# Second experts of a four-part transformer kernel: a first tile table from five chunks' counts, a second one inside the loop, and the last three chunks' routing between the tiles

## The chip, the cores and the metric

The kernel runs on one core of a Trainium2 chip. The engines named are TensorE (PE, with PEld for its weight loads), VectorE (DVE), ScalarE (ACT), GpSimd (POOL) and SyncE (SP), which only issues transfers here. The metric is the device time of one execution in microseconds; lower is better. The kernel before took 1541.22 us in the median of three runs, from 1536.68 to 1544.96.

## The reference

Four parts follow each other on x of shape (4, 1024, 128), each added to x: attention 0, eight experts with one expert for each row, attention 1 (38 fixed offsets), and eight experts with two for each row. Only the last part is touched:

```
xn   = layernorm(layernorm(x)) * ln_gamma + ln_beta     (the second norm stands in the part itself)
abel = gelu(xn @ abel_w + abel_b)
topw, topi = top_k(xn @ moe_gate_w + moe_gate_b, 2);  topw = softmax(topw)
moe  = sum over the two experts e of topw_e * (gelu(xn @ ew1[e] + eb1[e]) @ ew2[e] + eb2[e])
moe  = moe @ expm(gens[0]) @ expm(gens[1]) @ expm(gens[2])
gate = sigmoid([abel, moe] @ gc_w + gc_b)
x    = x' + abel * (1 - gate) + moe * gate
```

The reference computes all experts for all rows. The kernel computes each row only for its two experts.

## The kernel before, in words

The 4096 rows of x lie in SBUF as 32 blocks of 128 rows. Each engine runs its own in-order program. The four parts are separated by barriers (L911). Inside a part one list of work items is written out by hand (`order`), every engine walks that same list, takes the items that concern it, and waits on semaphores. So where an item stands in the list fixes what is ahead of it in the queue of every engine that has a share in it. Items that need a PSUM bank get the next slot of a ring: ring S has three slots of 1024 columns, ring A two of 512.

**Routing of the second experts.** It goes by chunks of 512 rows, numbered 0 to 7. For a chunk: `q1` (DVE, statistics), `p1` (POOL, 1/sqrt), `q2` (DVE, applies the norm and takes new statistics), `p2` (POOL), `q3` (DVE, applies the second norm), `copy` (ACT), `nT` (PE turns the rows, ACT scales them), `lg1` (PE, logits), `top` (DVE, the best two experts), `rank` (PE, counts per expert), `pos` (DVE, the place of each row, and the running count `base`), and eight `send` items (POOL, L1469): each scatters 128 rows of 144 floats to the DRAM array xq, where each expert has a region of its own. The chunks 0 to 3, and 4 up to its first send, are routed inside the second attention; chunk 5 has got there as far as `copy`.

**The second experts' part, before** (`Ffn1.order`, L1961 on). First the rest of the routing: the sends of chunk 4 (seven are left), `nT` to the sends of chunk 5, and everything for chunks 6 and 7, with five `ab` items between them (`ab`: the dense product xn @ abel_w of one chunk, its bias on DVE at L2190, the gelu on ACT). Then `tiles` (DVE, `expert_tiles`, L1142): from the counts it computes, for each of 71 tiles of 128 rows, its first row in xq and its expert. SP writes eight pad blocks behind the last row of each expert (L2041), waits for all sends and for the table, and then loads the tiles (L2051) into six buffers. Four `fold` items (PE, 24 products; ACT copies them) multiply the second expert matrices by the matrix exponential; PE waits there for three weight loads that SP issues at the start of the part.

**The loop** runs over the tiles. For step t: `turn1` t (PE turns the tile; DVE loads the expert number and copies that expert's first matrix and bias to `wq`, L2197), `up1` t-2 (PE two products, ACT gelu, DVE copies the row numbers, L2203), `down1` t-4 (PE, DVE adds the bias, L2209, POOL scatters the result to the DRAM array yq, L2246), and at odd t up to 63 `pre` (DVE, L2213 and L2214). The load of tile t waits until tile t-6 has been turned and its row numbers copied. The result buffers are five, so the bias addition of tile n waits for the scatter of tile n-5 to have landed. After the loop, eight blocks are loaded from yq, combined and written out.

The first experts (39 tiles, the second part of the kernel) already work in two steps: `tiles0` part 0 gives the first 17 tiles from the counts of three batches, part 1 the rest, and SP's pad writes stand between loads 16 and 17.

Of the kernel before, what the change touches and what calls it, by code (L numbers as in the profile page):

```python
# [732 lines left out]
def attn0_vector(p, k, f0, dve, ve):  # L733
# [4 lines left out]
    for w in k.items:  # L738
# [29 lines left out]
        elif w.kind == "tiles0":  # L768
# [4 lines left out]
            tiles0(p, dve, ve, f0, 0)  # L773
# [167 lines left out]
class Ffn0:  # L941
    loads = ("thr", "upto", "tix", "t128", "pads")

    def __init__(self, p, st, route):
# [15 lines left out]
        self.cnt, self.nt, self.left, self.cs, self.jump, self.upto17, self.done, self.done128 = (within(p.mid, at, 8) for at in rest)  # L960
# [181 lines left out]
def expert_tiles(dve, ve, k, base, first, tix, ne):  # L1142

    sm = k.small
    by_e = lambda t: t[:].rearrange("p (e k) -> p e k", e=8)
    by_t = lambda t: t[:].rearrange("p (t e) -> p t e", e=7)
    dve.then(ve.tensor_tensor(k.cnt[:], base[:], first[:], ALU.subtract))
    dve.then(ve.tensor_tensor(by_e(k.more), k.cnt[:, :, None].broadcast_to([128, 8, 32]), by_e(sm["thr"]), ALU.is_gt))
    dve.then(ve.tensor_reduce(k.nt[:], by_e(k.more), AX.X, ALU.add))
    ve.tensor_scalar(k.jump[:], k.nt[:], -128.0, float(CAP), ALU.mult, ALU.add)  # L1150
    dve.then(ve.tensor_tensor(by_e(k.upn), k.nt[:, None, :].broadcast_to([128, 8, 8]), by_e(sm["upto"]), ALU.mult))
    dve.then(ve.tensor_reduce(k.cs[:], by_e(k.upn), AX.X, ALU.add))
    ve.tensor_scalar(k.gone[:], sm["t128"][:], 1.0 / 128, k.cs[:, 7:8], ALU.mult, ALU.is_ge)
    dve.then(ve.tensor_tensor(by_t(k.past), by_t(sm[tix]), k.cs[:, None, 0:7].broadcast_to([128, ne, 7]), ALU.is_ge))
    ve.tensor_reduce(k.et[:], by_t(k.past), AX.X, ALU.add)
    dve.then(ve.tensor_tensor(by_t(k.hop), by_t(k.past), k.jump[:, None, 0:7].broadcast_to([128, ne, 7]), ALU.mult))
    dve.then(ve.tensor_reduce(k.row[:], by_t(k.hop), AX.X, ALU.add))
    dve.then(ve.tensor_tensor(k.row[:], k.row[:], sm["t128"][:], ALU.add))
    dve.then(ve.scalar_tensor_tensor(k.over[:], k.row[:], -8.0 * CAP, k.gone[:], ALU.add, ALU.mult))
    dve.then(ve.tensor_tensor(k.row[:], k.row[:], k.over[:], ALU.subtract))  # L1160
    ve.tensor_copy(k.rowi[:], k.row[:])
    return ve.tensor_copy(k.eti[:], k.et[:])


def tiles0(p, dve, ve, k, part):

    sm, base, first = k.small, k.route.small["base"], k.route.small["first"]
    by_e = lambda t: t[:].rearrange("p (e k) -> p e k", e=8)
    lo, n = (FULL0, NE - FULL0) if part else (0, FULL0)
# [3 lines left out]
    dve.then(ve.tensor_tensor(by_e(k.more), k.cnt[:, :, None].broadcast_to([128, 8, 32]), sm["thr"].rearrange("p (e k) -> p e k", e=8), ALU.is_gt))  # L1173
# [6 lines left out]
    dve.then(ve.tensor_tensor(by_e(k.upn), left[:, None, :].broadcast_to([128, 8, 8]), sm["upto"].rearrange("p (e k) -> p e k", e=8), ALU.mult))  # L1180
# [3 lines left out]
    dve.then(ve.tensor_tensor(by_t(k.past), by_t(sm["tix"]), k.cs[:, None, 0:7].broadcast_to([128, n, 7]), ALU.is_ge))  # L1184
# [10 lines left out]
    ve.tensor_copy(k.eti[:, to], k.et[:, to]).then_inc(p.sem("v_row0").h, 1)  # L1195
    if not part:
        dve.then(ve.tensor_scalar(k.upto17[:], k.cs[:], float(FULL0), None, ALU.min))
        ve.tensor_copy(k.done[:, 0:1], k.upto17[:, 0:1])
# [4 lines left out]
def ffn0_vector(p, k, one, dve, ve):
    S, A, x = p.S, p.A, p.x
    for w in k.items:
# [12 lines left out]
        elif w.kind == "tiles0":  # L1218
# [710 lines left out]
class Ffn1:  # L1929
    def __init__(self, p, st, route, ahead):  # L1930
# [13 lines left out]
        self.cnt, self.nt, self.cs, self.jump = (sb(n, [128, 8]) for n in ("cnt", "nt1", "cs1", "jump"))  # L1944
        self.more, self.upn = sb("more1", [128, 256]), sb("upn1", [128, 64])
# [15 lines left out]
    def order(self, o, S, A):  # L1961
# [511 lines left out]
```

## Time and profile before

| what | value |
|---|---|
| median of three runs | 1541.22 us (1536.68 to 1544.96) |
| the profiled execution's own time | 1534.28 us |
| its span, first to last instruction | 1532.2 us |
| busy share: PE, DVE, ACT, POOL | 83%, 76%, 49%, 47% |
| mean granted clock of TensorE | 0.893 of full speed |
| second experts' part | about 1339 to 1532 us |

Times in the rows are microseconds from the start of the span. The second experts' part is the last eighth of the kernel: routing until about 1387, the loop until about 1501, the end until 1532. An engine's busy share over the whole kernel says little about this part, so the rows are taken from it alone, apart from one group from the first experts, which have the two-step table already.

### The profile page before, as it was taken

How to read it: one execution, taken by the hardware profiler on the slowest of the kernel's cores; microseconds unless marked ns; L12 is line 12 of the kernel's file. 1: busy time of each engine (PE TensorE's matmuls, PEld its weight loads, DVE VectorE, ACT ScalarE, POOL GpSimd, SP SyncE). 2: the span in 40 equal slices, each digit the busy share in tenths (PEclk: the TensorE clock that was granted, in tenths of full speed). 3: DMA queues.
4: the chain of work that ended last, by engine and by line, in shares of the span. 5: the costliest groups of instructions: out<-in, count | busy, mean ns of one | idle time of the engine just before them, and what ended most of it. 6: DMA issues, size and time to landing. Idle time of an engine off the chain costs nothing.

```text
span 1532.2 us, 37817 instructions
## 1 busy us (share of the span) xinstructions
PE 1267.5 (83%) x13524; PEld 866.5 (57%) x13524; DVE 1165.9 (76%) x3833; ACT 749.5 (49%) x1523; POOL 716.9 (47%) x1043
## 2 busy tenths in 40 slices
PE   4599889988898988999887899868998898766980
PEld 2354544545454444554444899747777676665770
DVE  5588697896888878989765665557999988873556
ACT  1145555554565545555555465235554343224773
POOL 3023232233332332333223544468887898574664
PEclk9689999999999989999999899968887777567995
DMA  4755717557165572564760211021121112032335
GB/s 117 106 95 91 113 27 111 78 91 119 27 102 88 82 119 31 90 112 64 119 210 25 87 53 36 14 65 45 45 60 45 37 52 72 25 131 71 98 95 171
DMA packets 73882, 123.21 MB, mean 80 GB/s; under 512 B 17535, under 2 KB 46084, under 8 KB 72801
## 3 DMA queue, kind: packets, MB, share of 16 engines
q1 hardware_dynamic: 64472, 105.26, 36.3%
q0 software_dynamic: 7616, 13.59, 2.7%
q10 hardware_dynamic: 1608, 1.95, 0.7%
q8 instruction: 109, 1.79, 0.5%
q14 instruction: 77, 0.62, 0.1%
HBM read 30.40 MB, written 17.60 MB: 31 GB/s over the span
## 4 chain that ended last, share of the span: by engine, by line
PE 36%; DVE 31%; POOL 11%; issue 11%; DMA 4%; ACT 4%; DVEq 1%; SPq 1%; POOLq 0%; ACTq 0%
DVE first L833 5%; PE A L632 5%; PE S L615 4%; PE S L1100 4%; PE S L604 4%; DVE S L836 4%; POOL xq L1469 3%; DMA Qp<-mT 3%; DVE tA L812 2%; PE A L1107 2%; DVE tB L813 2%; PE A L2109 2%; PE S L1660 2%; POOL big L895 2%; PE S L596 1%
## 5 line engine op out<-in xcount | busy, mean ns | idle before, releaser
L717 ACT ACTIVATE P<-S 128x512 f32<-128x512 f32 (+3 forms) x768 | 333.2, 490 | 286.1 <-PE S L615 281.8
L907 POOL TENSOR_SCALAR_AFFINE_SELECT P<-P 128x256 f32<-128x256 f32 (+1 forms) x256 | 117.4, 463 | 390.1 <-ACT P L717 389.9
L615 PE MATMUL S<-Qp,Kp 121*128 121x512 f32 (+3 forms) x768 | 253.7, 395 | 37.1 <-DMA Qp<-mT 11.7
L604 PE MATMUL S<-Kp,Qp 120*128 120x512 f32 (+3 forms) x768 | 253.9, 400 | 32.9 <-DMA Kp<-big 16.1
L836 DVE CUSTOM_DVE_ANT_0 S<-S,later 128x512 f32<-128x512 f32 (+3 forms) x512 | 239.1, 513 | 45.2 <-PE S L604 44.1
L604 PEld LDWEIGHTS S<-Kp,Qp 120*128 120x128 f32 x768 | 135.3, 198 | 167.3 <-issue 73.0
L615 PEld LDWEIGHTS S<-Qp,Kp 121*128 121x128 f32 x768 | 140.5, 194 | 113.4 <-issue 24.1
L833 DVE TENSOR_REDUCE first<-S 128x1 f32<-128x512 f32 x256 | 164.4, 683 | 48.6 <-PE S L604 48.3
L632 PE MATMUL A<-P,V 128*9 128x512 f32 (+3 forms) x1536 | 176.1, 507 | 5.3 <-POOL P L907 5.2
L2246 POOL DMA_INDIRECT yq<-yq,id x71 | 69.8, 983 | 45.9 <-DVE yq L2209 21.6
L1893 POOL TENSOR_TENSOR prod<-mid,kT 128x128 f32<-128x128 f32 x160 | 74.2, 497 | 27.9 <-ACT mid L1728 21.9
L895 POOL TENSOR_TENSOR big<-tA,big 128x1024 fp32r<-128x1024 f32 x28 | 66.3, 2369 | 43.5 <-ACT big L679 43.5
L1469 POOL DMA_INDIRECT xq<-n,posu x64 | 67.7, 1057 | 39.9 <-DVE posu L1453 20.6
L1660 PE MATMUL S<-kT,Qm 32*32 32x64 f32 x4096 | 61.3, 237 | 28.2 <-DVE sc L1821 14.6
L1100 PE MATMUL S<-xgT,we 128*128 128x128 f32 x624 | 80.0, 284 | 2.9 <-ACT we L1123 2.2
L1100 PEld LDWEIGHTS S<-xgT,we 128*128 128x128 f32 x624 | 76.6, 200 | 3.5 <-issue 2.4
L1660 PEld LDWEIGHTS S<-kT,Qm 32*32 32x32 f32 x4096 | 48.5, 111 | 42.5 <-DVE sc L1821 20.4
L836 DVE DVE_READ_ACCUMULATOR2_ANT mx<- 128x1 f32 x512 | 71.4, 139 | 0.0
L1303 POOL DMA_INDIRECT ys<-yo,id x39 | 38.4, 984 | 67.5 <-DVE yo L1274 66.2
L1265 DVE SCALAR_TENSOR_TENSOR uu<-th,S 128x512 f32<-128x512 f32 x39 | 26.8, 688 | 46.5 <-ACT th L1135 46.4
L1776 ACT ACTIVATE big<-S 128x1024 f32<-128x1024 f32 x32 | 32.8, 1024 | 53.5 <-PE S L1677 53.3
L2197 DVE COPY wq<-e 128x258 f32 x71 | 22.4, 315 | 44.2 <-ACT hq L2147 28.8
(356 smaller groups left out, 2680.4 us busy)
## 6 DMA issues: line engine op xcount, KB each, us to landing
Qp<-big SPq DMA_DIRECT2D x63, 256.0 KB
Kp<-big SPq DMA_DIRECT2D x62, 256.0 KB
Qp<-big SPq DMA_DIRECT2D x63, 128.0 KB
Kp<-big SPq DMA_DIRECT2D x62, 128.0 KB
xq<-xq SPq DMA_DIRECT2D x71, 72.0 KB
yb<-yq SPq DMA_DIRECT2D x8, 528.0 KB, 7.0
big<-in_w SPq DMA_DIRECT2D x4, 1024.0 KB, 9.4
big<-vt SPq DMA_DIRECT2D x32, 128.0 KB
```

The costliest lines, as they stand in the source:

```text
L604: te.matmul(S[s][:, 512 * h:512 * h + n], Q[0:120, h, 128 * qt:128 * qt + 128], K[0:120, h, 512 * part:512 * part + n], start=True, stop=T ...
L615: te.matmul(S[s][:, 512 * h + c:512 * h + 512], K[0:121, h, 128 * kb:128 * kb + 128], Q[0:121, h, 512 * qh + c:512 * qh + 512], start=True ...
L632: ins = te.matmul(A[oa][o:o + 9, c:512], k.V[u // 8 % 2][:, kb, 2 * (u % 8) + h, :], k.P[(e.n - 1) % NP0][:, h, c:512], start=kb < 2, stop ...
L717: se.activation(k.P[(w.n - 1) % NP0][:, h, c:512], S[s][:, 512 * h + c:512 * h + 512], ACT.Exp, scale=SCALE0).then_inc(p.done("st").h, 1)
L833: ve.tensor_reduce(k.first[:, h, qt - 4:qt - 3], S[s][:, 512 * h:512 * h + 512], AX.X, ALU.max).then_inc(p.done("mx").h, 1)
L836: ins = ve.tensor_tensor_reduce(out=of, in0=of, in1=k.later[:, 512 - n:512], scale=1.0, scalar=-3e38, op0=ALU.add, op1=ALU.max, accum_out= ...
L895: ge.tensor_tensor(k.RH[name][:, 1 - high, :, c], k.tA[:], k.RH[name][:, high, :, c].bitcast(F32), ALU.subtract).then_inc(p.sem("g_rope_l" ...
L907: ge.affine_select(P[:, :, start:c + 128], P[:, :, start:c + 128], [[0, 2], [1, wide]], ALU.is_ge, 0.0, base=start - c, channel_multiplier ...
L1100: ins = te.matmul(S[s][:, c:c + 128], k.we[t % NW][:, c:c + 128], k.xgT[t % NH][:], start=True, stop=True)
L1469: ge.indirect_dma_start(r.xq, bass.IndirectOffsetOnAxis(r.posu[q][:, h, i:i + 1], 0), r.n2[q][h][:, i, :], None).then_inc(p.sem(f"d_xq{q}" ...
L1660: ins = te.matmul(C[32 * q:32 * q + 32, 64 * h:64 * h + 64], k.Qm[c % 2][rows, j, 128 * i + 32 * q:128 * i + 32 * q + 32], k.kT[c % 2][row ...
L1893: ins = ge.tensor_tensor(prod[:, n, :], q, kT[:, at:at + 128], ALU.mult)
```

## The change

`tiles0` and `expert_tiles` become one function, `two_tables`, used by both expert parts. For the second experts `KNOWN1 = 5` chunks are known when the part starts and `FULL1 = ceil((5*2*128*4 - 8*127)/128) = 33` tiles can surely be filled from them. The part now starts with `tiles` 0 (33 tiles), the remaining sends of chunk 4, and parts of chunks 5 and 6; the four `fold` items now stand ahead of `rank` and `pos` of chunk 5 and of `q2`, `p2`, `q3`, `copy` of chunk 6. The loop then starts. Between its steps stand the rest of the routing of chunks 6 and 7 (table `beside`), one send a step (24 of chunks 5 to 7, from step 1 on), all eight `ab` items (steps 0, 4, 12, 20, 28, 36, 44, 52; before, steps 8 and 16 and the others ahead of the loop) and `tiles` 1 with the second table (38 tiles) at step 14. SP waits only for five chunks' sends and the first table, loads tiles 0 to 26, then writes the eight pad blocks, loads tiles 27 to 32, waits for all sends, the pads and the second table, and loads the rest. DVE and PE get one wait each that is met early (`d_f1e`, `v_row`).

```diff
@@ class Ffn1, order
-        c = NC1 - 4
-        send(c, 2)
-        routing(c + 2, "q1", "p1")
-        routing(c + 1, "nT", "lg1")
...
-        routing(c + 3, "rank", "pos")
-        o.add("tiles")
-        send(c + 2, 8)
-        send(c + 3, 8)
-        o.add("ab", 4, ring="S")
+        a, b, c = KNOWN1, KNOWN1 + 1, KNOWN1 + 2
+        beside = {1: (a, "send"), 2: (b, "nT", "lg1"), 3: (b, "top"), 4: (c, "q1", "p1"), 5: (b, "rank", "pos"), 6: (c, "q2", "p2"), 8: (c, "q3", "copy"),
+                  10: (c, "nT", "lg1"), 11: (c, "top"), 13: (c, "rank", "pos")}
+        o.add("tiles", 0)
+        send(a - 1, 4)
+        routing(a, "nT", "lg1")
+        routing(b, "q1", "p1")
+        routing(a, "top")
+        send(a - 1, 8)
         for f in range(4):
             o.add("fold", f, ring="S")
-        o.add("ab", 5, ring="S")
+        routing(a, "rank", "pos")
+        routing(b, "q2", "p2", "q3", "copy")
+        sends = [(n // 8 + a, n % 8 + 1) for n in range(8 * (NC1 - a))]
         for t in range(NE1 + 4):
-            if t in (8, 16):
-                o.add("ab", 5 + t // 8, ring="S")
+            if t % 8 == 4 or t == 0:
+                if (t + 4) // 8 < NC1:
+                    o.add("ab", (t + 4) // 8, ring="S")
+            if t in beside:
+                routing(beside[t][0], *[kind for kind in beside[t][1:] if kind != "send"])
+            if t == 14:
+                o.add("tiles", 1)
             if t < NE1:
                 o.add("turn1", t, ring="S")
             if 0 <= t - 2 < NE1:
                 o.add("up1", t - 2, ring="S")
+            if t and sends:
+                send(*sends.pop(0))
@@ ffn1_sync
-    sp.wait_ge(p.sem("v_end"), 1)
-    for e in range(8):
...
-    sp.wait_ge(p.sem("d_pad"), 16 * 9)
...
-    sp.wait_ge(p.sem("v_row"), 1)
-    for t in range(NE1):
...
+    sent(KNOWN1)
+    sp.wait_ge(p.sem("v_row"), 1)
+    for t in range(FULL1 - NX1):
+        load(t)
+    sp.wait_ge(p.sem("v_end"), 1)
     for e in range(8):
         end = ye.value_load(k.endi[0:1, e:e + 1], min_val=0, max_val=8 * CAP - 128)
         ye.dma_start(k.xq[bass.ds(end, 128), :], k.small["pads"][:]).then_inc(p.sem("d_pad").h, 16)
+    for t in range(FULL1 - NX1, FULL1):
+        load(t)
+    sp.wait_ge(p.sem("d_pad"), 16 * 9)
+    sent(NC1)
+    sp.wait_ge(p.sem("v_row"), 2)
+    for t in range(FULL1, NE1):
+        load(t)
@@ ffn1_tensor, "down1"
+            pe.wait_ge(p.sem("v_row"), 1 if t < FULL1 else 2)
@@ ffn1_vector
+        elif w.kind == "tiles" and not w.at[0]:
+            two_tables(dve, ve, k, sm["base"], sm["first"], "tix1", NE1, FULL1, 0, p.sem("v_row"))
+            dve.wait_ge(p.sem("v_row"), 1)
         elif w.kind == "tiles":
             ve.tensor_copy(k.endi[:], sm["base"][:]).then_inc(p.sem("v_end").h, 1)
-            expert_tiles(dve, ve, k, sm["base"], sm["first"], "tix1", NE1).then_inc(p.sem("v_row").h, 1)
-            dve.wait_ge(p.sem("v_row"), 1)
+            two_tables(dve, ve, k, sm["base"], sm["first"], "tix1", NE1, FULL1, 1, p.sem("v_row"))
+            dve.wait_ge(p.sem("v_row"), 2)
@@ ffn1_vector, "turn1"
+            dve.wait_ge(p.sem("d_f1e"), 16 * 3)
             ve.tensor_copy(k.w[t % 4][:], k.e1[:, bass.ds(expert[t] * 258, 258)]).then_inc(p.sem("v_w").h, 1)
```

For the first experts the merged function does what `tiles0` did.

## Rows read from the trace of the kernel before

**Rows 1.** Windows: busy us and instructions of each engine, granted clock, DMA share, GB/s.

```profile
1339.00:1366.00 27.00, 17.11 (x84) 14.90 (x84) 20.30 (x132) 6.66 (x9) 20.99 (x24) 0.50 0.41 142
...
1387.60:1397.70 10.10, 6.70 (x28) 6.00 (x29) 1.93 (x11) 4.50 (x13) 0.00 (x0) 0.50 0.22 59
1397.70:1434.00 36.30, 32.37 (x233) 28.00 (x233) 20.24 (x110) 26.45 (x76) 23.43 (x24) 1.00 0.33 90
```

**Rows 2.** Timeline (start, us, engine, line, work, idle before): sends and first load.

```profile
1339.31 0.96 POOL L1469 DMA_INDIRECT xq<-n,posu  x1 [5.14 <-DVEq L915]
...
1358.73 1.27 POOL L1469 DMA_INDIRECT xq<-n,posu  x1 [0.30 <-issue]
...
1384.55 0.96 POOL L1469 DMA_INDIRECT xq<-n,posu  x1 [0.30 <-issue]
1387.68 11.26 SPq L2051 DMA_DIRECT2D xq<-xq  x10
```

**Rows 3.** Timeline, POOL: result scatters of tiles 0, 25 and 70.

```profile
1397.75 0.99 POOL L2246 DMA_INDIRECT yq<-yq,id  x1 [12.24 <-DVE yq L2209]
...
1436.15 0.98 POOL L2246 DMA_INDIRECT yq<-yq,id  x1 [0.30 <-issue]
...
1500.26 0.98 POOL L2246 DMA_INDIRECT yq<-yq,id  x1 [0.31 <-issue]
```

**Rows 4.** Timeline, DVE: two weight copies, two tiles apart, and the last.

```profile
1406.94 0.30 DVE L2197 COPY wq<-e 128x258 f32 x1 [0.78 <-ACT hq L2147]
...
1409.71 0.30 DVE L2197 COPY wq<-e 128x258 f32 x1 [0.78 <-ACT hq L2147]
...
1493.50 0.30 DVE L2197 COPY wq<-e 128x258 f32 x1 [0.47 <-issue]
```

**Rows 5.** Timeline, DVE: routing steps q2, top, ab, q3, pos.

```profile
1353.27 1.18 DVE L1396 TENSOR_SCALAR n<-x,mv,rs 128x128 f32<-128x128 f32 x4 [1.03 <-POOL rs L1462]
...
1355.68 0.16 DVE L1429 TENSOR_TENSOR lg<-A,mb 128x32 f32<-128x32 f32 x1
...
1357.74 0.68 DVE L2190 TENSOR_TENSOR big<-S,abr 128x512 f32<-128x512 f32 x1
...
1358.34 0.23 DVE L1424 COPY n<-idt 128x4 f32<-128x4 f32 x2
...
1359.08 1.11 DVE L1396 TENSOR_SCALAR n<-n,mv,rs 128x128 f32<-128x128 f32 x4
...
1366.99 0.19 DVE L1447 TENSOR_TENSOR pa<-A,base 128x32 f32<-128x32 f32 x1
...
1367.93 0.17 DVE L1453 CAST posu<-posf 128x8 uint32<-128x8 f32 x1
```

**Rows 6.** Timeline, PE: turning and logits of chunk 7, fold, up products at both clocks.

```profile
1360.34 1.09 PE L194 MATMUL S<-ident,n 128*128 128x128 f32 x4 [2.01 <-DVE n L1396]
...
1362.39 1.84 PE L1359 MATMUL A<-mw,nT 128*128 128x8 f32 x8 [0.96 <-ACT nT L1381]
...
1368.66 3.77 PE L2090 MATMUL S<-Rg,e2T 128*128 128x129 f32 x24
...
1394.31 1.18 PE L2102 MATMUL S<-xqT,wq 128*128 128x128 f32 x4
...
1398.17 0.61 PE L2102 MATMUL S<-xqT,wq 128*128 128x128 f32 x4
```

**Rows 7.** Timeline, SP: the last weight load of the part is issued.

```profile
1340.90 0.47 SPq L2035 DMA_DIRECT2D e<-in_e  x1
```

**Rows 8.** DMA issues from 1338 to 1344: KB each, us to landing.

```profile
e<-in_e SPq DMA_DIRECT2D x1, 1032.0 KB, 8.2
```

**Rows 9.** Timeline, first experts: second table's first and last step on DVE, the pads on SP.

```profile
865.60 0.16 DVE L1172 SCALAR_TENSOR_TENSOR mid<-base,first 128x8 f32<-128x8 f32 x1
...
870.15 0.45 DVE L1195 CAST mid<-mid 128x22 uint32<-128x22 f32 x1
...
882.70 8.60 SPq L1045 DMA_DIRECT2D xs<-low  x8
```

More of the change, by code:

```diff
@@ L959, in __init__ @@
         rest = iter(range(0, 64, 8))
-        self.cnt, self.nt, self.left, self.cs, self.jump, self.upto17, self.done, self.done128 = (within(p.mid, at, 8) for at in rest)
+        self.cnt, self.nt, self.left, self.cs, self.jump, self.ahead, self.done, self.done128 = (within(p.mid, at, 8) for at in rest)
         self.more, self.upn = within(p.mid, 64, 256), within(p.mid, 320, 64)
@@ L1139, in flat, with two_tables @@
     return t[:].rearrange("p n d -> p (n d)")
-def expert_tiles(dve, ve, k, base, first, tix, ne):
+def two_tables(dve, ve, k, base, first, tix, ne, full, part, signal):
     sm = k.small
     by_e = lambda t: t[:].rearrange("p (e k) -> p e k", e=8)
[L1146 to L1169, printed above, removed]
+    lo, n = (full, ne - full) if part else (0, full)
     to = slice(lo, lo + n)
@@ L1179, in tiles0 @@
     left = k.left if part else k.nt
[L1180 removed]
+    dve.then(ve.tensor_tensor(by_e(k.upn), left[:, None, :].broadcast_to([128, 8, 8]), sm["upto"][:].rearrange("p (e k) -> p e k", e=8), ALU.mult))
     dve.then(ve.tensor_reduce(k.cs[:], by_e(k.upn), AX.X, ALU.add))
@@ L1944, in __init__ @@
         self.cnt, self.nt, self.cs, self.jump = (sb(n, [128, 8]) for n in ("cnt", "nt1", "cs1", "jump"))
+        self.left, self.ahead, self.done, self.done128 = (sb(n, [128, 8]) for n in ("left1", "upto1f", "done1", "done128f"))
         self.more, self.upn = sb("more1", [128, 256]), sb("upn1", [128, 64])
@@ L2037, in ffn1_sync, with load @@
     ye.dma_start(k.xq[8 * CAP:8 * CAP + 128, :], k.small["pads"][:]).then_inc(p.sem("d_pad").h, 16)
-    sp.wait_ge(p.sem("v_end"), 1)
-    for e in range(8):
-        end = ye.value_load(k.endi[0:1, e:e + 1], min_val=0, max_val=8 * CAP - 128)
-        ye.dma_start(k.xq[bass.ds(end, 128), :], k.small["pads"][:]).then_inc(p.sem("d_pad").h, 16)
-    sp.wait_ge(p.sem("d_pad"), 16 * 9)
-    for q in range(NQ1):
-        sp.wait_ge(p.sem(f"d_xq{q}"), 16 * 2 * G * len(range(q, NC1, NQ1)))
-    sp.wait_ge(p.sem("v_row"), 1)
-    for t in range(NE1):
+    def load(t):
         if t >= NX1:
@@ L2129, in ffn1_scalar @@
                           S[s][:].rearrange("p (h n) -> p h n", h=2)[:, :, 0:387], ACT.Copy).then_inc(p.done("fold").h, 1)
-        elif w.kind == "tiles":
+        elif w.kind == "tiles" and w.at[0]:
             act.wait_ge(p.sem("v_gap"), NC1)
```

46 lines of the change are left out of this document (16 added, 30 removed).

## The prediction

> **What bounds the kernel now.** I read the windows first, then the timeline of the second experts' part, then the groups of instructions by line. Everything before 1339 us is untouched, so the clock of the old trace serves for both kernels.
>
> From 1339 to 1387 the part routes. POOL is the busy one (21.0 of 27 us in the first window, [rows 1]): a send takes 0.96 us and 0.30 between two, 1.26 us each, and the last starts at 1384.55; the first tile's load is issued 3.1 us after it, at 1387.68 [rows 2]. TensorE runs at 0.50 of full speed there, the 1.2 GHz level; in the loop it is at 1.00, 2.4 GHz, after some 8 us of unbroken work at the start [rows 1].
>
> In the loop the first result leaves at 1397.75, tile 25's at 1436.15, tile 70's at 1500.26 [rows 3]: 45 tiles in 64.1 us, 1.42 each. DVE's weight copies of two tiles that are two steps apart start 2.77 us apart [rows 4], so DVE's queue (expert number, copies, bias, every second step the `pre`) gives a beat of 1.385 us: it is the loop's bound, with PE close behind (32.4 of 36.3 us busy, [rows 1]). POOL needs only one scatter a tile, 0.98 and 0.30 between, 1.28. The last weight copy to the last scatter is 6.8 us [rows 3, 4].
>
> **The change, part by part.**
>
> *Earlier start.* The first load now waits for seven sends of chunk 4 and the first table. Three sends run from 1339.3 to 1343 [rows 2]. DVE makes the table: the first experts' second one takes 4.7 us for 22 tiles [rows 9]; 33 tiles in place of 22 widen four steps a little, estimate 4.9, so it ends about 1344.6. `q1` of chunk 6 follows: `q2` is 2.4 us, of which 1.18 is its apply [rows 5], so `q1` is the other 1.2. POOL's `p1` must run before the last four sends; For `p1` I take 1.3: DVE stands idle 1.03 us for it before the apply [rows 5], and POOL may have begun earlier (bounds 1.0 and 2.0). So they run 1347.3 to 1352.3, the last starting at 1351.2. First load at 1351.2 + 3.1 = 1354.3, against 1387.7: 33.4 us earlier.
>
> *What the front of the loop waits for.* The four folds now stand before `rank` and `pos` of chunk 5. PE has to wait for the weights: the last is issued at 1340.9 [rows 7] and lands 8.2 us later [rows 8], at 1349.1. Two folds are 24 instructions in 3.77 us at the low clock [rows 6], so four are 7.5 and end at 1356.6 (the bound below is half, if the clock has risen: 1353). Then `rank` 0.5, `pos` 1.1, `q2` 2.4, `p2` 1.3, `q3` 1.85 (1358.34 to 1360.19) [rows 5] end at 1364.0. The first `ab` (0.7, [rows 5]) and the expert number's load put DVE's first weight copy at 1365.4. PE's and POOL's share in these steps leaves the end open from 1362 (folds at the high clock) to 1367. In the old loop I let the beat start with the first load, 1387.7. So of the 33.4 us about 22 are left when the beats begin.
>
> *Work moved into the loop, on its bounding queue.* DVE now does between steps: `top` twice at 2.1 (1355.68 to 1357.74), `pos` twice at 1.1, `q1` 1.2, `q2` 2.4, `q3` 1.85 [rows 5], the second table 4.7 [rows 9] plus 0.5 for 38 tiles: 17.0 us. Of the eight `ab`, seven come after the first copy: 7 x 0.7 = 4.9. Together 22. Where nothing waits, the last scatter is at 1365.4 + 70 x 1.385 + 22 + 6.8 = 1491.2, while it is 1500.26 now. The old loop by the same sum, with its two `ab`, is 1387.7 + 97.0 + 1.4 + 6.8 = 1492.9, so it loses 7.4 us to stalls (the low clock of its first tiles, waits for loads). Even a new loop that loses nothing gains only 9 us, and one that loses as much as the old is at 1498.6, 1.7 us faster. All that decides are the stalls that the mixture adds.
>
> *New stalls.* (a) Step 10 has `nT` and `lg1` of chunk 7 in front of PE's tile work: 1360.34 to 1364.23, 3.9 us [rows 6], and the bias addition of that step stands behind. The same chain stood ahead of `top` before. I take 4 (bounds 0 and 5). The first `ab` at step 4 behind PE's two up products: 1.5 (0 to 3). (b) Steps 15 to 24 put a send and a scatter on POOL, 1.26 + 1.28 = 2.54 us, against DVE's 1.385. By DVE's sum, step 14 ends at 1365.4 + 15 x 1.385 + 17.0 + 1.4 + the 4 and 1.5 of (a) = 1410.1. POOL then starts scatter n at 1410.5 + 2.54 (n - 10), the twentieth at 1436. DVE may run five tiles ahead, since its bias addition waits for the scatter five back to land (2.3 us, taken from the last send's start to the issue of the first load, less 0.8 for SP): tile 25 at 1438.3 at the earliest, against 1436.15 now [rows 3]. The buffers so eat most of the 11.6 us that ten steps are too long. (c) SP writes the eight pads between loads 26 and 27; on the first experts that takes 8.6 us [rows 9]. Load 26 goes out at about 1424, load 27 then at 1433, its tile is turned at 1435.5, when POOL's pace would have had it at 1433 (its bias addition at step 27 is tile 23's, with scatter 18 landed). Tile 25's bias comes two steps later, 2.8 us, and its scatter some 1.5 after that: 1440, from 1437 if the pads are hidden to 1445 if POOL doesn't pace. (b) and (c) run beside each other, so they are one term of this length and not two.
>
> *After tile 25.* The 45 tiles as before, 64.1 us, plus `ab` 5, 6 and 7 at steps 36, 44, 52, which stood earlier: 3 x 0.7 on DVE, 0.8 with PE's share, 2.4. The last scatter is at 1440 + 64.1 + 2.4 = 1506.5. The end from there is untouched. The waits `d_f1e` and `v_row` on DVE and PE cost nothing: the weights are there at 1349, the second table is done fifteen steps before its first tile.
>
> The sum: 1506.5 - 1500.3 = +6.2 us, a span of 1538.4 and, with the 2.1 us around it, 1540.5 for the profiled execution's 1534.28. That execution is 7 us under the median of 1541.22, so the predicted median is 1541.22 + 6.2 = 1547.4. Within 0.5%, 7.7 us, a measurement of this kernel can't tell a difference from none.
>
> One rule weighs on POOL's term. A send that runs while DVE applies a norm takes 1.27 us in place of 0.96 [rows 2, 5]: 0.31 more. The Trainium skill (SBUF — State Buffer, section "SBUF: two separate sides") says that DVE, in some forms of its instructions, and GpSimd take the shared port pair by an exclusive lock, and the other fully blocks. By the row the 24 sends cost up to 7 us more in the loop, where nearly every one has a DVE copy beside it; by the rule each could lose a whole DVE instruction. The scatters of the loop, 0.98 beside the same copies [rows 3], speak for little, so the sum takes nothing.
>
> **The rivals.**
>
> *1. Only DVE's queue counts* (for the other side: faster). The stalls of (a) to (c) fall into one another, and the folds run at the high clock, so that the first copy is at 1362. Then 1362 + 97 + 22 + 6.8 + 4 = 1491.8, 8.5 us under now: 1532.7. For it: POOL in all has 102 transfers of 1.27 = 130 us from 1339.3, end at 1473 with its four `p` steps. Against it: POOL is idle from 1352.3 to the end of `q2` at 1361, again until `p1` of chunk 7 at step 4 (some 8 us), and the five buffers don't hold ten steps of 1.15 us excess. It decides if tile 25's scatter comes before 1430. With half of that, 1538. Chance 0.25, half of it below 1533.5.
>
> *2. POOL and PE slow in steps 3 to 24* (slower). Sends at 1.27 + 0.30 instead of 1.26: 20 x 0.31 = 6 us. And PE at 1.2 GHz while its tiles come singly: an up product is 1.18 in place of 0.61 [rows 6], a tile some 1 us more, of which DVE's own pauses hide all but 0.3 on 15 steps, 4.5. Together 1547.4 + 10.5 = 1558. It decides where sends in the loop average over 1.2 us. Chance 0.2.
>
> *3. The pads in full* (slower). If POOL doesn't pace steps 23 to 27, the 9 us between loads 26 and 27 less the 2.8 that six loaded buffers cover come on top: +4, 1551. Chance 0.1.
>
> **How the numbers follow.** Likeliest 0.45, 1547.4, its own range 1541 to 1554: 0.28 of it within 0.5%, 0.17 above 1548.9. Rival 1 gives 0.12 faster and 0.13 same, rival 2 0.19 slower and 0.01 same, rival 3 0.06 slower and 0.04 same. Sum: faster 0.12, same 0.46, slower 0.42. The range goes from rival 1's lower half to just beyond rival 2: 1533 to 1561.
>
> **What would show it.** First load near 1354; DVE's first `wq` copy near 1365, later than that load by 11 us with PE waiting at the fold until 1349; POOL idle twice between 1352 and 1374; step 14 over at 1410; weight copies 2.5 us apart from there to step 24, a bias addition waiting for a scatter; a gap of some 9 us on SP between loads 26 and 27; from tile 30 on 1.42 us a tile; last scatter at 1506. It is wrong if tile 25's scatter is before 1433 (the routing hides beside the tiles) or after 1447 (the loop is held by sends or by the low clock), or if the rows after tile 30 run at another pace.

## The result, and the profile after

The changed kernel took 1548.61 us in the median of 15 runs (1541.1 to 1552.21), the kernel before 1534.63 (15 runs, 1528.84 to 1544.96). The ratio is 1.0075, with a 95% interval of 1.0055 to 1.0095: 11.5 us slower (the two medians are 14.0 apart). The forecast was +6.2 us, with 0.46 on no difference that can be told and 0.42 on slower; slower is what came. Below, microseconds between versions are taken from the ratios or from counts in single traces; each ratio is to the runs of the kernel before that were recorded with it.

The profiled execution took 1549.08 us (span 1547.3). What lies ahead of the part is the same in both kernels, yet the part starts at 1342.85 after and 1339.06 before; the unchanged kernel, profiled a second time, started it at 1344.94. So in what follows times inside the part are counted from its first weight load, written "+". Two executions of the unchanged kernel agree in such counts to about 2 us at the last scatter (+161.2 and +159.2).

SP of the changed kernel (start, us, queue, line, work). The first row is the part's first weight load, from which is counted; the others answer [rows 2, 9].

```profile
1342.85 0.33 SPq L2000 DMA_DIRECT2D e2T<-in_e2T  x1
...
1357.88 70.73 SPq L2011 DMA_DIRECT2D xq<-xq  x27
1429.39 8.22 SPq L2024 DMA_DIRECT2D xq<-pads  x8
1438.46 66.74 SPq L2011 DMA_DIRECT2D xq<-xq  x44
```

SP loads the first tile at +15.0 where it was +48.6, and eight pads keep SP from load 27 for 9.1 us.

Windows of the changed kernel (start:end, us, busy us and instructions of PE, PEld, DVE, ACT, POOL, then granted clock, DMA share, GB/s), against [rows 1]:

```profile
1339.00:1366.00 27.00, 14.56 (x87) 13.48 (x86) 12.48 (x73) 4.04 (x5) 9.11 (x11) 0.63 0.39 136
1366.00:1387.00 21.00, 13.76 (x75) 12.76 (x75) 13.57 (x78) 10.53 (x25) 8.75 (x11) 0.62 0.12 36
1387.00:1410.00 23.00, 17.12 (x100) 14.84 (x100) 13.62 (x76) 10.15 (x29) 16.77 (x17) 0.78 0.25 76
1410.00:1440.00 30.00, 16.84 (x106) 15.00 (x106) 14.36 (x73) 12.00 (x34) 20.26 (x22) 0.83 0.31 94
1440.00:1470.00 30.00, 26.51 (x185) 23.52 (x186) 15.29 (x79) 18.77 (x53) 19.16 (x20) 0.94 0.32 89
1435.00:1440.00 5.00, 0.00 (x0) 0.00 (x0) 0.65 (x3) 0.00 (x0) 3.78 (x5) 0.66 0.40 125
```

In the first window, which holds 3.8 us less of the part, POOL fell from 20.99 busy us to 9.11 and DVE from 20.30 to 12.48: the part opens with engines that wait for each other. In the mixed steps (second to fourth window) no column is full, but the busy time leaves out the 0.30 us ahead of each transfer on POOL and the time ahead of each weight copy on DVE. With 22 x 0.30 added, POOL's 20.26 us of the fourth window are 26.9 of 30, and the old loop, for which DVE's queue was read as the bound, had DVE busy for 20.24 us of 36.3 [rows 1]. TensorE's clock, as a mean over each window, is 0.62 to 0.83 there, so part of each ran at 1.2 GHz and part at 2.4, where the old loop had 1.00. In the last row PE does nothing at all for 5 us.

POOL of the changed kernel, against [rows 2, 3]. The bracket is the idle time ahead and what ended it.

```profile
1364.86 0.19 POOL L1438 TENSOR_SCALAR rs<-mv 128x4 f32<-128x4 f32 x1 [9.14 <-DVE mv L1367]
...
1380.12 0.20 POOL L1438 TENSOR_SCALAR rs<-mv 128x4 f32<-128x4 f32 x1 [10.16 <-DVE mv L1367]
...
1415.16 0.99 POOL L2231 DMA_INDIRECT yq<-yq,id  x1 [3.64 <-DVE yq L2194]
...
1438.28 0.99 POOL L2231 DMA_INDIRECT yq<-yq,id  x1 [0.30 <-issue]
1439.57 0.96 POOL L1446 DMA_INDIRECT xq<-n,posu  x1 [0.31 <-issue]
1440.84 0.99 POOL L2231 DMA_INDIRECT yq<-yq,id  x1 [0.30 <-issue]
...
1446.51 0.98 POOL L2231 DMA_INDIRECT yq<-yq,id  x1 [0.83 <-DVE yq L2194]
1448.53 0.98 POOL L2231 DMA_INDIRECT yq<-yq,id  x1 [1.04 <-DVE yq L2194]
...
1515.48 0.98 POOL L2231 DMA_INDIRECT yq<-yq,id  x1 [0.30 <-issue]
```

POOL first idles 9 us ahead of chunk 6's `p2` and 10 us ahead of chunk 7's `p1`. Scatter 10 leaves at 1415.16. From there one scatter and one send take 2.57 us a step until scatter 20 at 1440.84, then tiles 24 and 25 come late from DVE.

Where the time went, in all runs: the scatter of tile n in us from the first weight load. The runs are described below; `routing_first` to `table_inside` are built on the order of the kernel before.

| run | first `wq` copy | 0 | 10 | 20 | 25 | 70 | ratio to before, 95% |
|---|---|---|---|---|---|---|---|
| before | 40.6 | 58.7 | 74.7 | 90.3 | 97.1 | 161.2 | |
| before_again | 40.6 | 58.2 | 73.6 | 89.1 | 95.9 | 159.2 | |
| after | 25.8 | 40.2 | 72.3 | 98.0 | 105.7 | 172.6 | 1.0075 (1.0055 to 1.0095) |
| pads_spread | 25.4 | 39.8 | 70.1 | 95.9 | 102.4 | 168.7 | 1.0084 (1.0054 to 1.0114) |
| send5_early | 25.9 | 46.0 | 83.0 | 98.4 | 114.6 | 181.7 | 1.0145 (1.0115 to 1.0175) |
| send5_pads | 24.9 | 45.0 | 81.9 | 97.4 | 105.2 | 174.2 | 1.0113 (1.0083 to 1.0142) |
| send5_step6 | 25.3 | 38.5 | 72.1 | 94.2 | 100.7 | 168.8 | 1.0047 (1.0028 to 1.0065) |
| fold_late | 21.6 | 33.3 | 65.2 | 90.9 | 98.5 | 165.6 | 1.0042 (1.0025 to 1.0058) |
| routing_first | 41.5 | 47.8 | 65.8 | 80.5 | 88.4 | 155.9 | 1.0004 (0.9986 to 1.0022) |
| early_loads | 43.0 | 49.1 | 67.1 | 80.6 | 88.1 | 150.4 | 0.9927 (0.9906 to 0.9948) |
| extra_sends | 43.0 | 49.1 | 74.8 | 100.4 | 106.9 | 169.3 | 1.0046 (1.0028 to 1.0063) |
| mix_one | 32.5 | 39.5 | 72.0 | 95.3 | 101.7 | 165.9 | 1.0027 (1.0009 to 1.0046) |
| early_folds | 38.3 | 45.4 | 63.5 | 76.9 | 84.5 | 147.4 | 0.9895 (0.9873 to 0.9918) |
| table_inside | 37.8 | 48.8 | 67.0 | 87.0 | 93.9 | 157.2 | 0.9965 (0.9943 to 0.9987) |

The change starts the tiles 18.5 us earlier. Ten scatters later 2.4 of it are left, after ten more it is 7.7 behind, and the last scatter is 11.4 behind (13.4 against the second trace of the unchanged kernel), near the measured difference. The early start was real, and scatters 0 to 25 lost it and 8.6 us more.

### The profile page after: what moved, and what is told of

It reads as the page before. It is cut to its first block and busy times, and to the rows that moved or that the text cites. A ratio compares the mean times of both kernels' runs of the same rounds, so it can differ in the third digit from the quotient of the medians.

```text
span 1547.3 us, 37846 instructions
## 1 busy us (share of the span) xinstructions
PE 1267.9 (82%) x13524; PEld 868.3 (56%) x13524; DVE 1166.5 (75%) x3852; ACT 747.7 (48%) x1523; POOL 717.7 (46%) x1043
## 5 line engine op out<-in xcount | busy, mean ns | idle before, releaser
L1637 PE MATMUL S<-kT,Qm 32*32 32x64 f32 x4096 | 60.8, 235 | 27.3 <-DVE sc L1798 11.4
L1446 POOL DMA_INDIRECT xq<-n,posu x64 | 65.8, 1028 | 35.0 <-DVE posu L1430 15.5
L2082 PE MATMUL S<-xqT,wq 128*128 128x128 f32 x284 | 49.7, 303 | 12.9 <-ACT xqT L2119 7.2
```

Of the source, the lines that this page charges most:

```text
L1637: ins = te.matmul(C[32 * q:32 * q + 32, 64 * h:64 * h + 64], k.Qm[c % 2][rows, j, 128 * i + 32 * q:128 * i + 32 * q + 32], k.kT[c % 2][row ...
```

## The experiments

Theory P, at this point: the start is real, but what was put between the steps costs its chains of waits in full at the front (to scatter 10), and POOL's pairs of send and scatter in the middle (10 to 20). Theory L, the rival: POOL's backlog is taken up by the buffers, and the loss comes from late inputs, the pads above all.

### The pads one by one

```diff
-    for t in range(FULL1 - NX1):
+    for t in range(FULL1):
         load(t)
-    sp.wait_ge(p.sem("v_end"), 1)
-    for e in range(8):
...
+        if 20 <= t < 28:
+            sp.wait_ge(p.sem("v_end"), 1)
+            end = ye.value_load(k.endi[0:1, t - 20:t - 19], min_val=0, max_val=8 * CAP - 128)
```

> The changed kernel, with one edit: SP's eight pad writes stand one by one between loads 20 to 27 instead of in a block between loads 26 and 27, where TensorE was idle for 7.9 us until tile 27 had landed. Theory P (POOL's backlog): when that idle time came, POOL still had four or five scatters queued, so up to scatter 25 POOL is the bound and the pads cost only 1.3 us there; but the beat of DVE and TensorE restarts 4 us earlier without them, and POOL catches up afterwards: 3 to 5 us faster than the changed kernel. Rival S (SP's block is the whole loss of steps 20 to 30): 7 to 8 us faster. Rival C (POOL and the clock alone): 0 to 1 us.

The last scatter is 4.0 us earlier, but 2.2 of that are there at scatter 10 already, before any pad is written; that much is the spread between executions. From scatter 20 to 30 the run takes 12.9 us and the changed kernel 15.0: 2.05 us is what the pads en bloc cost. The ratio is no better than the changed kernel's own, so the 3 to 5 us of theory P are not shown for the whole kernel. Two rows of the changed kernel are what goes away:

```profile
1428.91 0.29 DVE L2194 TENSOR_TENSOR yq<-A,big 128x129 f32<-128x129 f32 x1 [0.42 <-DMA yq<-yq,id]
...
1440.39 0.45 PE L2075 MATMUL S<-ident,xq 128*128 128x128 f32 x1 [7.90 <-DMA xq<-xq]
1442.74 0.29 DVE L2194 TENSOR_TENSOR yq<-A,big 128x129 f32<-128x129 f32 x1 [5.56 <-PE A L2090]
```

PE idles 7.9 us for tile 27 and DVE's bias addition 5.56 us behind it; most of both is hidden behind POOL's backlog.

### Chunk 5's sends ahead of the loop

```diff
-        routing(b, "q2", "p2", "q3", "copy")
-        sends = [(n // 8 + a, n % 8 + 1) for n in range(8 * (NC1 - a))]
+        routing(b, "q2", "p2")
+        send(a, 8)
+        routing(b, "q3", "copy")
+        sends = [(n // 8 + a + 1, n % 8 + 1) for n in range(8 * (NC1 - a - 1))]
```

> The changed kernel, with one edit: all eight sends of chunk 5 stand ahead of the loop, behind p2 of chunk 6, where POOL was idle for 10 us; the sends of chunks 6 and 7 move up and end at step 16 instead of 24. Theory P: steps 17 to 24 go at DVE's beat, but the pads then hit in full, and tile 27 can't be there much before 1438 on the trace's clock, against 1440.4: 2 us faster than the changed kernel, 4 at most, and TensorE's wait for tile 27 gets longer than 7.9 us. Rival L (the latencies of the routing chain in steps 2 to 14 are the whole loss): no difference. A rival by which POOL's two transfers a step are all of it: 8 us faster.

> Both edits together: the pads spread over loads 20 to 27 and chunk 5's eight sends ahead of the loop. Theory P: neither the pads nor the two transfers a step are left from step 17 on, so the two gains are more than their sum alone: 9 to 12 us faster than the changed kernel, about level with the kernel before. Rival S: the same as with the spread pads alone, 7 to 8 us. Rival L: 0 to 2 us.

Both missed, by a flaw of the edit: with chunk 5's sends gone, chunk 6's sends start at step 1, ahead of chunk 6's own `pos` at step 5. POOL's queue is in order, so the first of them held `p1` of chunk 7 and the first scatters. POOL of send5_early shows this send and, 29 us on, the same for chunk 7:

```profile
1385.88 0.96 POOL L1446 DMA_INDIRECT xq<-n,posu  x1 [6.00 <-DVE posu L1430]
...
1414.93 0.96 POOL L1446 DMA_INDIRECT xq<-n,posu  x1 [9.89 <-DVE posu L1430]
```

The two runs say what sends placed too early in an in-order queue cost, net of what the edit was to gain (9.1 us at the last scatter with the pads en bloc, 5.5 with them spread), and nothing on POOL's backlog. The mended version starts the remaining sixteen sends at step 6 and has the pads spread:

```diff
-            if t and sends:
+            if t > 5 and sends:
```

> The changed kernel with the pads spread over loads 20 to 27, chunk 5's eight sends ahead of the loop, and the sixteen sends of chunks 6 and 7 beside steps 6 to 21 (in the run send5_early they stood from step 1 on, so that chunk 6's sends blocked POOL until its pos at step 5, and with them p1 of chunk 7 and the first scatters). Theory P: the count from the barrier to the last scatter is 168.7 us with the pads alone; five sends less beside the steps take 5 transfers of 1.27 us off POOL's backlog, of which 3 to 5 us are seen: 164 to 166 us, and scatter 10 is no later than with the pads alone (70.1 us). Rival L (the chains of the routing and DVE's queue in steps 2 to 14 alone): 168 to 169 us.

Scatters 10 to 20 now take 22.0 us and not 25.8, yet scatter 10 is 2.1 later than in pads_spread and the rest 1.9 slower, so the last scatter is where it was (+168.8 against +168.7). Theory P's 164 to 166 was missed, and so was its scatter 10. The medians are alike (1543.89 and 1544.23), and the intervals of the two ratios overlap. Eight sends off the loop are worth nothing that this pair shows; it spoke for L, but the spread between executions is as large as the effect, which is why POOL's part was priced by itself below.

### The folds behind chunk 5's and 6's routing

```diff
-        for f in range(4):
-            o.add("fold", f, ring="S")
         routing(a, "rank", "pos")
         routing(b, "q2", "p2", "q3", "copy")
+        for f in range(4):
+            o.add("fold", f, ring="S")
```

> The changed kernel with one edit: the four folds stand behind rank and pos of chunk 5 and the steps of chunk 6, right ahead of the loop, so that TensorE no longer waits for the weights (until 10 us after the barrier) in front of chunk 5's rank. Theory P: DVE was idle 10 us for that rank, the first weight copy comes 7 to 9 us earlier (17 to 19 us after the barrier against 25.8), but the first up products stand behind the folds, which end at 18 us: the first scatter at 33 to 36 against 40.2, and, as POOL's pairs and the pads follow at the same pace, the last scatter 4 to 6 us earlier: 167 to 169 against 172.6. A rival by which only what comes after step 14 counts: 172 to 173.

The first weight copy came 4.2 us earlier, less than the 7 to 9 expected. Scatter 0 is 6.9 us earlier, as expected, and the lead stays: 7.1 at scatters 10, 20 and 25, 7.0 at the last, more than expected. The ratio fell from 1.0075 to 1.0042; the two intervals just overlap. In the changed kernel's PE and DVE rows the chain is plain:

```profile
1353.01 6.27 PE L2070 MATMUL S<-Rg,e2T 128*128 128x129 f32 x32 [6.21 <-DMA e<-in_e]
...
1361.28 0.19 DVE L1424 TENSOR_TENSOR pa<-A,base 128x32 f32<-128x32 f32 x1 [9.96 <-PE A L1346]
```

PE waits at the fold for the weights and chunk 5's `rank` behind it, so DVE idles 9.96 us. This shift of the start goes through to the end unchanged; nothing in the loop takes it up.

### The unchanged kernel once more

> The kernel before, unchanged, to see by how much two executions of the same program differ in the second experts' part when it is counted from the barrier ahead of it (its first weight load is issued at 1339.1 in the trace shown, 1342.9 in the changed kernel's). Theory P counts 161.2 us from there to the last scatter: within 1 us of that here, while the start of the part may differ by some us. If the count differs by 3 us or more, single traces can't settle terms of that size.

It gave the spread used above: the start of the part moved by 5.9 us, the counts inside it by 2 at most, twice the 1 us expected. So a difference of up to 2 us at one scatter between single traces can't be told from none.

### All routing ahead of the loop

The routing list of the kernel before takes the place of the changed one, with two folds each where `ab` 2 and `ab` 3 stood; `ab` 2 to 7 stand in the loop, the pads behind load 5.

```diff
+        c = NC1 - 4
         o.add("tiles", 0)
+        send(c, 2)
...
+        routing(c + 3, "rank", "pos")
+        o.add("tiles", 1)
+        send(c + 2, 8)
+        sends = [(c + 3, n + 1) for n in range(8)]
```

> The two tables and the early loads stay, but the routing of chunks 5 to 7 stands ahead of the loop as in the kernel before, with two ab and the four folds between it (the other six ab are in the loop), and chunk 7's eight sends beside steps 1 to 8; the pads stand behind the sixth load. What the change overlaps is then only POOL's remaining sends and the load latency, nothing on DVE's or TensorE's queue. Theory P: the loop starts about 1374 to 1378 on the clock of the trace before instead of 1390, no step past the eighth has two POOL transfers, so the last scatter is 10 to 15 us before that of the kernel before: 10 to 15 us faster than the kernel before. Rival L (work beside the loop is hidden where it isn't on a chain, so the mixture is the better place for the routing): slower than the changed kernel, as the loop starts later than its 1369.

Nothing of the routing but chunk 7's eight sends is left in the loop, and the 11.4 us are gone: the mixture was the loss. The 10 to 15 us of gain that theory P expected over the kernel before are missed all the same, with a ratio of 1.0004. At scatter 25 the trace is 8.7 ahead of the kernel before; with `ab` items still among them the last 45 tiles then take 67.5 us, 3.4 more than before. The 5.3 us by which its last scatter is ahead do not show in the ratio; the spread of single traces is part of that.

### The kernel before with the change's early half alone

```diff
         routing(c + 2, "q1", "p1")
+        o.add("tiles", 0)
...
-        o.add("tiles")
+        o.add("tiles", 1)
         send(c + 2, 8)
-        send(c + 3, 8)
+        sends = [(c + 3, n + 1) for n in range(8)]
...
+            if t and sends:
+                send(*sends.pop(0))
```

This is a diff to the kernel before. The tables come from `two_tables`, and SP writes the pads behind load 5 and has the two waits of the changed kernel.

> Only the early loads of the change: the list of the kernel before with all routing, six ab and the folds ahead of the loop, the first table behind q1 of chunk 6, the second at the end of the routing, the pads behind the sixth load, and chunk 7's eight sends beside steps 1 to 8. Theory P: what it pays is the longer tables (4.4 us on DVE, in part hidden), what it gains is TensorE's idle time before the first tile and the wait for the last sends: the first up product 8 to 12 us earlier than in the kernel before, the last scatter at 149 to 153 us after the barrier against 161.2. The theory that work on POOL and DVE is what counts in sum (nothing gained, as 4.4 us of table are added) says 161 to 165.

0.9927: faster than both kernels, and +150.4 lies where it was expected. SP and POOL of this run:

```profile
1361.84 5.86 SPq L2027 DMA_DIRECT2D xq<-xq  x6
1376.82 8.21 SPq L2040 DMA_DIRECT2D xq<-pads  x8
1390.47 1.54 SPq L2027 DMA_DIRECT2D xq<-xq  x2
...
1393.22 0.99 POOL L2247 DMA_INDIRECT yq<-yq,id  x1 [4.88 <-DVE id L2204]
```

Six tiles lie ready long before DVE comes to them, the 8.2 us of pads run while SP has nothing else to do, and the first scatter is at +49.1 where it was +58.7. The changed kernel has the early table and loads as well. All that it does otherwise costs 172.6 - 150.4 = 22.2 us on top: above all the mixture of routing and tiles, but also the places of the folds and the pads.

### The price of a second transfer a step on POOL

```diff
+            if 9 <= t < 25:
+                o.add("extra", t - 9)
```

To early_loads; each `extra` is one scatter on POOL into a scratch tensor, and nothing else.

> early_loads with sixteen further scatters on POOL, one in each of steps 9 to 24, which write chunk 7's rows into a scratch tensor that nobody reads; nothing is added to any other engine. It prices two transfers a step on POOL (2.54 us against DVE's 1.385) by themselves. Theory P (POOL's pairs pace the loop, term (b) of the prediction): 16 x 1.15 = 18 us of excess less what the five result buffers and the loaded tiles hold (6 to 8), last scatter at 158 to 163 us from the barrier against 150.4. Rival L (POOL's backlog is taken up by buffers and by the pauses of the loop): last scatter at 150 to 153.

The last scatter is at +169.3, 18.9 us later, beyond even P's figure: sixteen scatters of 1.28 us are 20.5, and the whole loop won back 1.6. POOL and DVE of this run:

```profile
1420.42 0.96 POOL L2255 DMA_INDIRECT xz<-n,posu  x1 [0.31 <-issue]
1421.69 0.99 POOL L2251 DMA_INDIRECT yq<-yq,id  x1 [0.30 <-DVE id L2208]
1423.00 0.96 POOL L2255 DMA_INDIRECT xz<-n,posu  x1 [0.31 <-DVE id L2208]
1424.27 0.99 POOL L2251 DMA_INDIRECT yq<-yq,id  x1 [0.30 <-issue]
...
1424.78 0.29 DVE L2214 TENSOR_TENSOR yq<-A,big 128x129 f32<-128x129 f32 x1 [1.92 <-DMA yq<-yq,id]
```

POOL has 0.30 us between two transfers and never more, DVE's bias addition waits up to 1.9 us for a scatter five tiles back to land. The buffers put off the moment at which DVE starts to wait; they lower little, because POOL was already full at the start of these steps (early_loads: scatters 4 to 10 1.29 us apart, 10 to 20 1.35). L falls.

### One chunk's routing beside the tiles

```diff
-        routing(c + 3, "q1", "p1")
...
-        o.add("tiles", 1)
+        beside = {4: ("q1", "p1"), 6: ("q2", "p2"), 8: ("q3", "copy"), 10: ("nT", "lg1"), 11: ("top",), 13: ("rank", "pos")}
...
+            if t in beside:
+                routing(c + 3, *beside[t])
+            if t == 14:
+                o.add("tiles", 1)
...
-            if t and sends:
+            if t > 14 and sends:
```

To early_loads as well, with the pads one by one behind loads 20 to 27.

> early_loads with the whole routing of chunk 7 taken out of the stretch ahead of the loop and put beside steps 4 to 13, the second table at step 14, chunk 7's sends from step 15, the pads one by one at loads 20 to 27: about a third of the mixture of the changed kernel, with the good start kept. Theory P (what is mixed in costs its DVE time and its chains of waits in full, and the start is won back only in part): the loop starts 8 to 12 us earlier, last scatter at 154 to 158 us from the barrier, 4 to 8 over early_loads (150.4), ratio to the kernel before 0.995 to 0.998. Rival (one chunk's routing hides beside the tiles): last scatter at 145 to 148, ratio 0.988 to 0.991.

Both missed. The start is 9.6 us earlier at scatter 0, the last scatter 15.5 later than early_loads: one chunk's routing with the second table, which cost 9.6 us ahead of the loop, costs 25 inside it (the pads and the eight sends stand later too). From scatter 4 to 10 it takes 23.4 us where early_loads takes 7.7 (there 1.29 a tile), and from 10 to 20 the eight sends add 9.8, close to 8 x 1.28 = 10.2. POOL, PE, DVE and the window from scatter 2 to just before scatter 10:

```profile
1393.15 0.98 POOL L2243 DMA_INDIRECT yq<-yq,id  x1 [2.16 <-DVE yq L2206]
1398.83 0.98 POOL L2243 DMA_INDIRECT yq<-yq,id  x1 [4.70 <-DVE yq L2206]
1402.41 0.98 POOL L2243 DMA_INDIRECT yq<-yq,id  x1 [2.59 <-DVE yq L2206]
...
1412.52 1.20 PE L2094 MATMUL S<-xqT,wq 128*128 128x128 f32 x4 [4.25 <-DVE wq L2194]
1413.42 0.98 POOL L2243 DMA_INDIRECT yq<-yq,id  x1 [5.87 <-DVE yq L2206]
...
1392.08 0.29 DVE L2206 TENSOR_TENSOR yq<-A,big 128x129 f32<-128x129 f32 x1 [2.58 <-PE A L2102]
1397.76 0.29 DVE L2206 TENSOR_TENSOR yq<-A,big 128x129 f32<-128x129 f32 x1 [3.85 <-PE A L2102]
...
1405.99 0.17 DVE L2177 CAST endi<-base 128x8 uint32<-128x8 f32 x1
...
1411.42 0.17 DVE L2182 TENSOR_SCALAR w<-dd 128x32 f32<-128x32 f32 x1
...
1385.00:1413.40 28.40, 18.19 (x104) 16.24 (x103) 17.05 (x93) 10.41 (x28) 8.53 (x9) 0.73 0.15 41
```

DVE is busy 17.05 of 28.4 us and PE 18.19 at a clock of 0.73. That doesn't mean that DVE had room: its share of 0.60 is that of the old loop at full pace (20.24 of 36.3 us, [rows 1]). Of the 15.7 us that scatters 4 to 10 lose, DVE's rows give about 9, short gaps included, to what was added to its own queue, 5.6 of it the second table at step 14 (1405.99 to 1411.59), which also holds PE's up products for 4.25 and POOL for 5.87. About 6 go to two waits of the bias addition for PE, which stood around chunk 7's `nT` and `lg1` at step 10 (2.58 and 3.85). So both count: what a routing step takes of the queue that sets the pace, and what it makes that queue wait for on another engine.

### The folds in PE's pauses

To early_loads:

```diff
         routing(c + 2, "nT")
+        o.add("fold", 0, ring="S")
         routing(c + 2, "lg1")
...
+        o.add("fold", 1, ring="S")
         routing(c + 3, "nT")
+        o.add("fold", 2, ring="S")
         routing(c + 3, "lg1")
```

> early_loads (all routing ahead of the loop, first table after q1 of chunk 6, pads behind load 5, chunk 7's sends beside steps 1 to 8) with the four folds taken out of the block ahead of ab 5 and put into PE's pauses of the routing: fold 0 between nT and lg1 of chunk 6, folds 1 and 2 around nT of chunk 7, fold 3 where it was. If PE's folds stood on the path to DVE's first weight copy, last scatter at 146 to 149 us from the barrier (early_loads 150.4) and a ratio of 0.990 to 0.991. Rival: each fold delays rank and pos of chunks 6 and 7 by its own 1.9 us and the start with them, 150 to 153, ratio 0.993 to 0.995.

As expected: last scatter +147.4, with 1521.5 us and 0.9895 (0.990 to 0.991 expected). It is the fastest of all versions, 16.1 us under the kernel before by the ratio, 14.4 by the medians. First and last scatter:

```profile
1390.78 0.99 POOL L2251 DMA_INDIRECT yq<-yq,id  x1 [1.16 <-DVE yq L2214]
...
1492.80 0.98 POOL L2251 DMA_INDIRECT yq<-yq,id  x1 [0.30 <-issue]
```

POOL's wait for the first result fell from 4.88 us (early_loads) to 1.16.

### The second table at step 4

```diff
-        o.add("tiles", 1)
...
+            if t == 4:
+                o.add("tiles", 1)
```

To early_folds, with the pads one by one behind loads 12 to 19.

> early_folds with the second table (5.2 us of DVE, no wait for another engine) taken from in front of the loop and put at step 4, and the eight pads one by one behind loads 12 to 19. In steps 1 to 8 POOL has a send and a scatter a step (2.56 us) and DVE only 1.385, so by theory P (the part is paced by whichever queue is full at that place; what is put beside it is paid for only where it has a chain across engines) the table costs nothing there and the first weight copy comes 4 to 5 us earlier: last scatter at 143 to 145.5 us from the barrier (early_folds 147.4), less than 5 because POOL's sends of chunk 6 still end where they did; ratio to the kernel before 0.986 to 0.989. Rival (anything put between the steps costs its time, as in the changed kernel, where it stood at step 14): 147 to 149, ratio 0.989 to 0.991.

A miss, 0.9965 and +157.2, 9.9 us worse than early_folds, and beyond the rival too. Two things were changed at once, the table and the pads; the table accounts for the first 3.5 us (scatter 0), and 5.8 more are lost from scatter 12 to 20, where the pads stand. Three things that I had costed at nothing, in DVE's, POOL's and SP's rows:

```profile
1376.24 0.69 DVE L2193 TENSOR_TENSOR big<-S,abr 128x512 f32<-128x512 f32 x1 [2.11 <-PE S L2080]
...
1388.45 1.00 POOL L2250 DMA_INDIRECT yq<-yq,id  x1 [4.78 <-DVE yq L2213]
...
1395.89 0.36 SPq L2045 DMA_DIRECT2D xq<-pads  x1
1397.14 0.70 SPq L2032 DMA_DIRECT2D xq<-xq  x1
1398.60 0.36 SPq L2045 DMA_DIRECT2D xq<-pads  x1
```

DVE's table had stood beside PE's products for `fold` and `ab`; without it DVE waits for those (2.11 us for the last), and the first weight copy is 0.5 us earlier and not 4 to 5. Tile 0's bias addition comes at step 4 behind the table in DVE's queue, so POOL, which should have hidden the table, idles 4.78 us for it: scatter 0 is 3.5 later. And a pad and a load together take 2.3 to 2.8 us of SP against a beat of 1.385: from scatter 12 to 20 the run takes 16.7 us, early_folds 10.9. The same spread pads were cheap at loads 20 to 27 of pads_spread, most likely because POOL's 2.57 us a step covered them.

## Why the prediction was near, step by step

**The median: near by luck.** 1547.4 was predicted and 1548.61 measured, but the prediction stood on a median of 1541.22 for the kernel before, from three runs, and fifteen runs give 1534.63. That is 6.6 us too high, and the rise is 5.3 us (by the ratio) larger than the +6.2 predicted; the two errors nearly cancel. The prediction has to be judged by the rise and its terms.

**First load, folds, first copy: right.** Predicted 15.2 and 26.3 us after the first weight load, measured 15.0 and 25.8, with PE at the fold until the weights land. fold_late shows that this wait went through in full. The lead was counted in two ways, though: the old loop's beat was let start with its first load (1387.7), the new one's with its first weight copy. The old first copy is at +40.6, eight us ahead of that load. By scatter 0 the lead is 18.5 us, not 22.

**Sum of DVE's work moved in: right. (a): too small by half, and covered.** Scatter 10 was predicted at 71.4, measured 72.3, POOL idle twice as forecast (9.1 and 10.2 us). DVE's rows between the first copy and scatter 10 give 16.4 us of routing and table where 17.0 were taken, and 1.5 of `ab` where 1.4 were. Its waits for other engines are 10.6 us in all, where (a) took 5.5 and at most 8:

```profile
1370.76 0.29 DVE L2198 CUSTOM_DVE_ANT_0 junk<-big,gca 128x128 f32<-128x128 f32 x1 [1.63 <-ACT big L2105]
1374.12 0.19 DVE L1406 TENSOR_TENSOR lg<-A,mb 128x32 f32<-128x32 f32 x1 [1.74 <-PE A L1336]
...
1393.97 0.29 DVE L2194 TENSOR_TENSOR yq<-A,big 128x129 f32<-128x129 f32 x1 [2.59 <-PE A L2090]
1399.65 0.29 DVE L2194 TENSOR_TENSOR yq<-A,big 128x129 f32<-128x129 f32 x1 [3.67 <-PE A L2090]
```

The last two, 6.3 us, stand around `nT` and `lg1` of chunk 7, where 4 were taken. That the sum came out all the same is luck: the tile work of these steps took 18.1 us and not fifteen beats of 1.385, since the first tiles are copied back to back and have no bias addition yet.

**(b), POOL's pairs: right in pace, wrong in what follows.** Scatter 20 was predicted at 96.9 and measured at 98.0, at 2.57 us a step. The text let "the buffers so eat most of the 11.6 us" and allowed 4 us from scatter 20 to 25. That took only DVE's side; [rows 3] alone, with 1.28 for a scatter, would have given POOL's. extra_sends shows the error in it: with POOL full, the five results in the buffers are five scatters still to be issued, each 1.28. That is 6.4 us and not 4, and 1.1 came from before. POOL alone gives 1447.24 for scatter 25.

**(c), the pads: mis-sized by being folded into (b).** "They are one term of this length and not two" was nearly so: the last 1.3 us to 1448.53 are tile 27's lateness, and pads_spread finds 2.05 up to scatter 30. Together scatter 25 came at 105.7 and not 100.9; these 4.7 us, and 0.5 after it, make the difference between 6.2 and 11.4. The prediction's sign of being wrong, tile 25's scatter after 1447, was written on the old trace's clock: it is +107.9 from the first weight load, so the 1448.53 of this trace, +105.7, does not meet it. Rival 3 asked for 4 us of pads; half was there.

**After tile 25: right.** 66.95 us measured, 66.5 predicted.

**Rival 1 (DVE's queue alone)** is out: the tile 25 scatter, which had to come before 1430 (+90.9), came at +105.7. **Rival 2** had two legs. Sends at 1.27 did not occur: in the loop of the changed kernel 18 of 24 take 0.96 or 0.97 and one 1.21, and in extra_sends the sixteen take 0.96 or 0.97, beside DVE's copies. The one of 1.21 ran beside the second table on DVE (send at 1410.32, table from 1408.00 to 1413.03). The lock between DVE and GpSimd that the Trainium skill describes (SBUF — State Buffer, section "SBUF: two separate sides") leaves no mark beside the copies, and leaving it out of the sum was right. The low clock did occur (window means of 0.62 to 0.83), inside steps where engines waited anyway; what it cost by itself was not tried.

**What stays open:** the split of the 15.7 us in mix_one and of the waits under (a) is read from rows, and no run took one of these items out by itself; how much of the waits is the low clock of PE is not known. Nor is it shown why send5_step6 ends where pads_spread does, although it is 1.7 us ahead at scatters 20 and 25.

## What to carry to other kernels

Split a change of order into its halves before judging it: here the early table and loads are worth 11 us, and the rest of the change, the mixture above all, costs 22. A chunk's routing with a table cost 9.6 us ahead of this loop and 25 inside it: there its work came on top of the queue that set the pace, and every hop between engines held the loop's own work on both sides. Before sending work to an engine that "has room", count what that engine issues in exactly those steps, and look at what stands behind the new item in its queue; a buffer shifts such a loss and hardly reduces it (1.6 of 20.5 us in extra_sends). And look at every term by itself: a sum can be near with two of its parts wrong.

## What was not expected of the hardware

- Indirect transfers are issued at a fixed pitch: mostly 0.96 to 0.99 us and 0.30 between two, whatever they write (xq, yq or scratch), so sixteen more moved the last scatter by 18.9 us.
- SP needs 2.3 to 2.8 us for a pad at a place read from a table and a tile load (table_inside), where the loads of the loop alone keep up with 1.385.
- PE's idle stretch of 7.9 us and DVE's of 5.6 at tile 27 cost only about 2 us, since POOL was that far behind.
